# A four-layer graph network on one core: one-hot rows moved to ScalarE, edge offsets gathered in two places, the count in four pieces

## The chip, the cores and the metric

The kernel runs on one core of one Trainium2 chip. The metric is the device time of one execution in microseconds (us). Engines are named as in the profile: PE is TensorE (PEld its weight load), DVE is VectorE, ACT is ScalarE, POOL is GpSimd, SP is SyncE.

## What is computed

A graph with 3125 nodes (32 features each) and 100000 edges goes through four layers. Each layer normalises the node features, passes messages along the edges and adds the sums at the nodes.

```python
edge_index = jnp.stack([src, dst])
h = jnp.maximum(_layernorm(x, axis=-1), 0.0)
x = x + _L0_gnn_ref(h, edge_weight, edge_attr_3, edge_index, ...)   # spherical-harmonic messages, summed at dst
h = jnp.maximum(_layernorm(x, axis=-1), 0.0)
x = x + _L1_gnn_ref(h, edge_index, edge_attr_3, ...)                # three spline convolutions
h = jnp.maximum(_layernorm(x, axis=-1), 0.0)
x = x + _L2_gnn_ref(h, edge_attr_2, ..., edge_index)                # nine kernels per edge, summed at dst
h = jnp.maximum(_layernorm(x, axis=-1), 0.0)
x = x + _L3_gnn_ref(h, node_vec1, L3_gnn_W, L3_gnn_b, edge_index)   # masked sparse product
```

In the second layer a small network of two spline convolutions gives every node a vector `t` of three numbers, and the last convolution's positions are `clip(pseudo + t[col] - t[row], 0, 1)`, with row = src and col = dst.

## The kernel before

Edges lie in tiles of 128, one edge per partition, and the tiles in groups. The stages follow one another as blocks; all engines meet between two blocks. A sum at the nodes is a matmul: the messages are one operand and a one-hot row of each edge's node is the other, and PE adds in PSUM.

- **Ranking** (L271 to L463). The edges are sorted by blocks of 125 source nodes. DVE compares all 784 tiles with 25 block borders (L400), subtracts neighbours to one-hots (L401), and reduces them (L402). PE counts the one-hots with 200 matmuls of one column (L335). DVE reads the counts (L407), works out positions, and POOL scatters the edge records to `rec_tab` with 782 indirect DMAs (L294).
- **First spline pass** (L931 to L977): 102 groups of 8 tiles, two buffers. DVE makes `bask2` (L957), the one-hot rows `local` (L959, 8 x 125 columns) and `bask` (L962); PE multiplies (L974). ACT has nothing to do. A group's buffers are free when `scattered` says that PE is done with them.
- **Tables and local passes** `z2`/`e2` and `z3`/`e3`: a table block (L1074) multiplies the node features by all kernels on PE, copies out of PSUM on DVE and ACT and writes the table by DMA; a local pass (L770) gathers rows of it with POOL and adds at the source nodes.
- **First layer's edge pass** `e0` (the function `edge_phase`, L607, called at L1430 with `on_act` = 4 and `on_act_s` = 6). 102 groups of 8 tiles. POOL gathers for each group 8 tiles of `h0_tab` and 8 of `t_tab` (L643). DVE runs `message` of group g+1, then `split` of group g, and so on in turn. `message` (L1374) copies the gathered rows (L1388), multiplies them by the radial weights from PSUM (L1396, L1400, four pairs of tiles), reduces (L1406, L1407) and ends with L1424; it also adds `t[dst]` (L1422) and subtracts `t[src]` (L1423) in `att3`. `split` (L652) makes the residual of the bf16 split (L655), the narrow one-hots (L658), the wide one-hot rows of 782 columns for tiles 4 to 7 (L661), and the stationary operands of tiles 0 and 1 (L666). ACT makes the hidden layer (L1354), the middle part (L700) of group g, the high part (L686) of g+1, the wide rows of tiles 0 to 3 with a square and a Relu each (L692, L695), and then places the operands of tiles 2 to 7 with 24 small activations (L708). PE runs the radial matmuls of group g+2 (L1364) and then the scatter of group g (L745, 48 matmuls), in that order; the scatter waits at its third tile for all of ACT's placing (L740, L741).
- **Block behind `e0`** (L1437 to L1468): PE and DVE add the sums to X and normalise; PE transposes the result (L880); DVE clips `att3` (L1464), works out the spline weights (L544 to L574) and copies the transposed features (L884). The `z3` table follows.

Of the kernel before, what the change touches and what calls it, by code (L numbers as in the profile page):

```python
# [15 lines left out]
BF16 = mybir.dt.bfloat16  # L16
FP16 = mybir.dt.float16
I32 = mybir.dt.int32
ALU = mybir.AluOpType
# [13 lines left out]
C = 32  # L33
# [24 lines left out]
def build(nc, A, out):  # L58
    with ExitStack() as ctx:
# [39 lines left out]
        idx1s, idx1d = idx1[:, 0:TE], idx1[:, TE:2 * TE]  # L99
        basis = sb("basis", [EP, TE * 9])  # L100
        unit = basis[:, 0:TE * 5].rearrange("p (t k) -> p t k", k=5)
        basis8 = basis[:, 0:TE * 8].rearrange("p (t k) -> p t k", k=8)
        basis9 = basis[:, :].rearrange("p (t k) -> p t k", k=9)
        rec = basis[:, 0:T * REC].rearrange("p (t k) -> p t k", k=REC)
# [166 lines left out]
        with nc.Block() as block:  # L271
# [57 lines left out]

            @block.tensor  # L330
            def _(pe):
                pe.wait_ge(s["counted"], 1)
                for k in range(NB):
                    for b in range(NT):
                        mm = pe.matmul(ps[0:LB, 0, k * NT + b:k * NT + b + 1], onehot[:, k * LB:(k + 1) * LB, b], ones[:, 0:1],  # L335
                                       start=True, stop=True, skip_group_check=True)
                mm.then_inc(s["counted"], 1)
                pe.wait_ge(s["copied"], 1)
                pe.matmul(ps[0:LB, 1, 0:NB * NT], tri[0:LB, 0:LB], counts.rearrange("p k b -> p (k b)"), start=True, stop=True)
                pe.matmul(ps[0:EP, 2, 0:NB * NT], ones[0:LB, :], counts.rearrange("p k b -> p (k b)"), start=True, stop=True  # L340
                          ).then_inc(s["summed"], 1)
                pe.wait_ge(s["loaded"], 16)
                for c in range(CHUNKS):
                    if c >= 4:
                        pe.wait_ge(s["read"], c - 3)
                    out_ = ps[:, 4 + c % 4, 0:SIDE * NT]
                    pe.matmul(out_, tri, onehot[:, SIDE * c:SIDE * c + SIDE, :].rearrange("p t b -> p (t b)"), start=True, stop=False,
                              skip_group_check=True)
                    pe.matmul(out_, bc(ident[0:CHUNKS, c:c + 1], [CHUNKS, EP]), base_rows, start=False, stop=True, skip_group_check=True
                              ).then_inc(s["ranked"], 1)  # L350
                for c in range(CHUNKS):
                    pe.wait_ge(s["local_d"], c + 1)
                    for k in range(SIDE):
# [29 lines left out]
            def _(v):  # L383
# [16 lines left out]
                done(v.tensor_tensor(reached[:, :, 0:NT], bc(rec[:, :, 0:1], [EP, T, NT]), bc(steps[:, None, :], [EP, T, NT]), ALU.is_ge))  # L400
                v.tensor_tensor(onehot, reached[:, :, 0:NT], reached[:, :, 1:NT + 1], ALU.subtract).then_inc(s["counted"], 1)  # L401
# [4 lines left out]
                v.wait_ge(s["counted"], 2)  # L406
# [200 lines left out]
        def edge_phase(name, G, on_act, on_act_s, gathers, F, quad, rest, more):  # L607
# [25 lines left out]
            with nc.Block() as block:  # L633
                @block.gpsimd
                def _(gp):
                    for g in range(TE // G):
                        x = g % 2
                        if g >= 2:
                            gp.wait_ge(s[f"message{x}"], g // 2)
                        for key, table, idx, ng, run in gathers:  # L640
                            for k in range(G * ng):
                                here = g * G * ng + k
                                gp.indirect_dma_start(rows[key][:, x, k, :], None, table, bass.IndirectOffsetOnAxis(  # L643
                                    ap=idx[:, here:here + 1], axis=0)).then_inc(s[f"{key}{x}"], 16)

                @block.vector
                def _(v):
# [274 lines left out]
        local = carve(EP, [2, D1, P])  # L922
        bask = carve(EP, [2, D1, KN + 1])
        bask2 = carve(EP, [2, D1, 25])
        assert at[0] <= TE * 9
        at[0] = after_hats
        w1last = carve(KN + 1, [128])
# [3 lines left out]
        with nc.Block() as block:  # L931
# [10 lines left out]
            def _(gp):  # L942
                gp.iota(last_i, [[0, 1]], base=0, channel_multiplier=1).then_inc(s["number"], 1)

            @block.vector
            def _(v):
                v.memset(bask[:, :, :, KN:KN + 1], 1.0)
# [5 lines left out]
                with v.Fori(0, PAIRS1) as i:  # L953
                    for x in range(2):
                        here = bass.ds((2 * i + x) * D1, D1)
                        v.wait_ge(s[f"scattered{x}"], i + 1)
                        v.tensor_tensor(bask2[:, x].rearrange("p g (a b) -> p g a b", b=5), bc(hats[:, here, 0, :, None], [EP, D1, 5, 5]),  # L957
                                        bc(hats[:, here, 1, None, :], [EP, D1, 5, 5]), ALU.mult).then_inc(s["products"], 1)
                        v.tensor_tensor(local[:, x], bc(iota_n[:, None, :], [EP, D1, P]),  # L959
                                        bc(srcl[:, here][:, :, None], [EP, D1, P]), ALU.is_equal).then_inc(s[f"onehot{x}"], 1)  # L960
                        v.wait_ge(s["products"], 2 * i + (x + 1))
                        v.tensor_tensor(bask[:, x, :, 0:KN].rearrange("p g (a b) -> p g a b", b=5), bc(bask2[:, x, :, :, None], [EP, D1, 25, 5]),  # L962
                                        bc(hats[:, here, 2, None, :], [EP, D1, 25, 5]), ALU.mult).then_inc(s[f"message{x}"], 1)

            @block.tensor
            def _(pe):
                zero_blocks(pe, (s["scattered0"], s["scattered1"]))
                with pe.Fori(0, PAIRS1) as i:
                    for x in range(2):
                        to = offsets(pe, (2 * i + x) * D1, D1)  # L970
                        pe.wait_ge(s[f"onehot{x}"], i + 1)
                        pe.wait_ge(s[f"message{x}"], i + 1)
                        for k in range(D1):
                            mm = pe.matmul(flat[0:KN + 1, bass.ds(to[k], P)], bask[:, x, k, :], local[:, x, k, :], start=False, stop=False,  # L974
                                           skip_group_check=True)
                        mm.then_inc(s[f"scattered{x}"], 1)
                close_blocks(pe)  # L977
# [96 lines left out]
        def table_block(name, F, z_tab, more_v=None):  # L1074


            halves = F == 64
# [26 lines left out]
            with nc.Block() as block:  # L1104
                s = table_sems

                outs = ("out_a", "out_v")

                @block.sync
                def _(sp):  # L1110
# [119 lines left out]
        with nc.Block() as block:  # L1230
# [49 lines left out]
            def _(v):  # L1280
# [40 lines left out]
                v.wait_ge(s["mix"], 1)  # L1321
                v.scalar_tensor_tensor(m2[:, 0], w11[:, :, :, 0], PATH_11_0, m2[:, 0], ALU.mult, ALU.add)

        def layer0(env):
            s, name, G, PAIRS = env["s"], env["name"], env["G"], env["PAIRS"]
            x16 = carve(EP, [G, 16])
# [47 lines left out]
            def message(v, env, x, i):  # L1374
                g = 2 * i + x
                n = [0]
                per = 7

                def done(ins):
                    ins.then_inc(s["products"], 1)  # L1380
# [23 lines left out]
                for b in range(3):  # L1404
# [23 lines left out]
            env.update(sp=sp_prog, a_first=hidden, v_begin=v_begin, pe_first=radial, message=message)  # L1428
# [7 lines left out]
        spline_tmp = (carve(EP, [TE, 3]), carve(EP, [TE, 3]), carve(EP, [TE, 3, 2]), carve(EP, [TE, 2, 2]), carve(EP, [TE]))  # L1436
        with nc.Block() as block:  # L1437
            vec_norm, sca_norm = layer_norm(1)
            s = {k: sem("n0_" + k) for k in ("sum", "turned", "features", "spline")}

            @block.sync
            def _(sp):
# [16 lines left out]
            def _(v):  # L1459
# [10 lines left out]
        table_block("z3", 32, z3_tab)  # L1470
        local_phase("e3", 8, z3_tab, idxz, 7 * 64, 32, spline_conv)


# [267 lines left out]
```

## Time and profile before

| | us |
|---|---|
| median of 3 runs | 9464.26 (9463.66 to 9482.48) |
| profiled execution | 9459.75 |
| its span | 9458.0 |

| engine | busy us | share |
|---|---|---|
| PE | 4792.2 | 51% |
| PE weight load | 3037.4 | 32% |
| DVE | 5653.2 | 60% |
| ACT | 4180.8 | 44% |
| POOL | 5689.9 | 60% |

The shares are means over stages that have little in common: in the ranking's scatter POOL works nearly alone, in the first spline pass POOL and ACT do nothing, in `e0` four engines work at once. So each stage is read by itself, from the busy time in its stretch, the list of waits, and the timeline of one or two groups. A name in square brackets behind an instruction is what ended the idle time before it. Durations are those of one execution.

### The profile page before, as it was taken

How to read it: one execution, taken by the hardware profiler on the slowest of the kernel's cores; microseconds unless marked ns; L12 is line 12 of the kernel's file. 1: busy time of each engine (PE TensorE's matmuls, PEld its weight loads, DVE VectorE, ACT ScalarE, POOL GpSimd, SP SyncE). 2: the span in 40 equal slices, each digit the busy share in tenths (PEclk: the TensorE clock that was granted, in tenths of full speed). 3: DMA queues.
4: the chain of work that ended last, by engine and by line, in shares of the span. 5: the costliest groups of instructions: out<-in, count | busy, mean ns of one | idle time of the engine just before them, and what ended most of it. 6: DMA issues, size and time to landing. Idle time of an engine off the chain costs nothing. (4 is left out here: it accounts for less than half of the span.)

```text
span 9458.0 us, 95018 instructions
## 1 busy us (share of the span) xinstructions
PE 4792.2 (51%) x22004; PEld 3037.4 (32%) x22011; DVE 5653.2 (60%) x9839; ACT 4180.8 (44%) x10474; POOL 5689.9 (60%) x5692
## 2 busy tenths in 40 slices
PE   6210036654333337777777777533335777743333
PEld 3210035543222223344343432222223444422222
DVE  6210088334999979999999974444447898920000
ACT  0760001333333326777777763333323777743332
POOL 3777700001777747777777750477774777757775
PEclk5555578777555557888888885555557999965655
DMA  1020000988777741111111116766662333320102
GB/s 34 4 36 6 4 18 17 294 287 277 244 243 244 244 119 20 21 20 21 20 21 20 21 19 231 219 175 171 173 161 81 107 108 107 107 25 14 14 14 12
DMA packets 344351, 939.23 MB, mean 99 GB/s; under 512 B 158215, under 2 KB 193247, under 8 KB 331252
## 3 DMA queue, kind: packets, MB, share of 16 engines
q0 software_dynamic: 260032, 608.93, 25.2%
q1 hardware_dynamic: 84232, 329.44, 11.0%
q14 instruction: 68, 0.56, 0.0%
q8 instruction: 19, 0.31, 0.0%
HBM read 647.58 MB, written 290.39 MB: 99 GB/s over the span
## 5 line engine op out<-in xcount | busy, mean ns | idle before, releaser
L793 POOL DMA_INDIRECT work<-z_tab,idxz x1632 | 1680.9, 1030 | 1908.1 <-SPq L784 1409.7
L745 PE MATMUL ps<-work 128*128 128x391 bf16 x9792 | 1921.0, 358 | 818.7 <-ACT work L708 692.0
L828 PE MATMUL ps<-work 128*64 128x125 f32 (+2 forms) x4896 | 1106.7, 415 | 2133.1 <-DVE work L1067 1460.6
L803 ACT ACTIVATE work<-iota_n,recs 128x125 bf16<-128x125 f32 x2448 | 753.0, 387 | 2100.0 <-PE ps L828 2047.9
L828 PEld LDWEIGHTS ps<-work 128*64 128x64 f32 (+2 forms) x4896 | 860.9, 190 | 2380.4 <-issue 2296.5
L745 PEld LDWEIGHTS ps<-work 128*128 128x128 bf16 x9792 | 1001.9, 105 | 1745.0 <-ACT work L708 757.2
L708 ACT ACTIVATE work<-work 128x96 bf16<-128x96 bf16 x4488 | 1211.6, 360 | 118.3 <-DVE work L673 115.0
L1060 DVE TENSOR_TENSOR work<-work,basis 128x512 f32<-128x512 f32 x1224 | 772.4, 693 | 719.3 <-DMA work<-z_tab,idxz 717.4
L643 POOL DMA_INDIRECT work<-zl_tab,idx x816 | 856.3, 1049 | 374.5 <-issue 263.2
L294 POOL DMA_INDIRECT rec_tab<-basis,idx x782 | 790.2, 1011 | 350.8 <-issue 246.5
L643 POOL DMA_INDIRECT work<-h_tab,idx x816 | 776.7, 952 | 349.4 <-issue 248.4
L793 POOL DMA_INDIRECT work<-y_tab,idx x816 | 769.9, 943 | 320.9 <-issue 248.4
L643 POOL DMA_INDIRECT work<-t_tab,idx x816 | 813.3, 997 | 248.7 <-issue 248.7
L1140 PE MATMUL ps<-work,nodeT 128*125 128x320 bf16 (+1 forms) x1750 | 617.0, 442 | 362.8 <-DVE work L1196 214.2
L1196 DVE COPY work<-ps 125x384 f32<-125x384 f32 x700 | 351.0, 552 | 573.6 <-DMA z_tab<-work 347.0
L1688 DVE TENSOR_SCALAR work<-deg_s 125x25 f32<-125x25 f32 x1 | 0.2, 180 | 1047.2 <-PEq L784 1047.2
L1065 DVE TENSOR_TENSOR work<-work 128x1024 f32<-128x1024 f32 x612 | 587.0, 959 | 21.1
L1174 ACT ACTIVATE work<-ps 125x384 f32<-125x384 f32 (+1 forms) x700 | 308.4, 502 | 604.9 <-DMA z_tab<-work 350.7
L1364 PE MATMUL ps<-work 65*128 65x384 f32 x1632 | 561.9, 498 | 26.7 <-DVE work L1400 22.1
L1400 DVE TENSOR_TENSOR work<-ps,work 128x384 f32<-128x384 f32 x816 | 524.2, 684 | 0.0
L692 ACT ACTIVATE work<-iota_h,dst_r 128x782 bf16<-128x782 f16 x510 | 480.1, 941 | 41.2
L1140 PEld LDWEIGHTS ps<-work,nodeT 128*125 x1750 | 300.8, 178 | 586.7 <-issue 270.0
(300 smaller groups left out, 6897.4 us busy)
## 6 DMA issues: line engine op xcount, KB each, us to landing
z_tab<-work SPq DMA_DIRECT2D x100, 1680.0 KB
z_tab<-work SPq DMA_DIRECT2D x100, 700.0 KB
work<-z_tab,idxz POOLq DMA_INDIRECT x1632, 3.9
work<-ew_tab SPq DMA_DIRECT2D x102, 256.0 KB
z_tab<-work SPq DMA_DIRECT2D x100, 195.0 KB
work<-h_tab,idx POOLq DMA_INDIRECT x816
work<-t_tab,idx POOLq DMA_INDIRECT x816, 2.4
work<-zl_tab,idx POOLq DMA_INDIRECT x816, 2.9
```

What stands on the lines that cost most here:

```text
L294: gp.indirect_dma_start(rec_tab, bass.IndirectOffsetOnAxis(ap=idx1s[0:rows, t:t + 1], axis=0), rec[0:rows, t, :], None).then_inc(moved, 16)
L643: gp.indirect_dma_start(rows[key][:, x, k, :], None, table, bass.IndirectOffsetOnAxis(ap=idx[:, here:here + 1], axis=0)).then_inc(s[f"{key ...
L708: o = a.activation(stat[:, x, 0:3, k, C * q:C * q + C], part[:, x, :, k, :][:, :, 0:C], ACT.Copy, scale=quad4[:, x, k, q:q + 1])
L745: mm = pe.matmul(ps[:, 2 * u + h, 0:HW], w, ohr[:, x, k, h * HW:(h + 1) * HW], start=False, stop=False, skip_group_check=True)
L793: gp.indirect_dma_start(rows[:, x, k, :], None, table, bass.IndirectOffsetOnAxis(ap=idx[:, g * G + k:g * G + k + 1], axis=0)).then_inc(s[f ...
L803: o = a.activation(square[:, x, k, :], iota_n[:, :], ACT.Square, bias=srcl[:, bass.ds(g * G + k, 1)], scale=-1.0)
L828: mm = pe.matmul(flat[0:F, bass.ds(to[k], P)], out_of(x, k), local[:, x, k, :], start=False, stop=False, skip_group_check=True)
L1060: o = v.tensor_tensor(prod[:, few, 4 * d1:4 * d1 + 4], rows[:, x, few, line * d1:line * d1 + 4 * F].rearrange("p g (k f) -> p g k f", k=4) ...
L1065: v.tensor_tensor(prod[:, :, 0:half], prod[:, :, 0:half], prod[:, :, half:2 * half], ALU.add).then_inc(s["products"], 1)
L1140: mm = pe.matmul(ps[0:P, c % BANKS, 0:(b - a) * F], hst[n][0:K, bass.ds(j * P, P)], wst[0:K, side[n], (25 * k0 + a) * F:(25 * k0 + b) * F] ...
L1364: mm = pe.matmul(ps[0:EP, 2 + 2 * b + k % 2, 0:384], hid[:, x, k * EP:(k + 1) * EP], w2mix, start=True, stop=True, skip_group_check=True)
L1400: o = v.tensor_tensor(prod2[:, k], bc(rad[:, t, 256:384].rearrange("p (r c) -> p r c", c=8)[:, :, None, :], [EP, 16, 3, 8]), bc(f1[:, k].r ...
```

## The change

It has four parts. (1) In `e0` `on_act` is 5 and not 4: ACT makes five of the eight wide one-hot rows, DVE three. (2) The gathers of `t_tab` leave `e0`'s groups: behind each group's 8 gathers POOL makes 6 of them into `t_dst`, free space in `basis`, and the last 204 run beside the `z3` table. The addition of L1422 leaves the message, and one over all tiles, the clip and the spline weights stand in a block of their own between the `z3` table and `e3`. (3) In the first spline pass ACT makes the one-hot rows of tiles 4 to 7 with squares and a Relu, DVE those of tiles 0 to 3, and PE waits for ACT's at tile 4. (4) In the ranking L400 and L401 run over four pieces of 196 tiles, and PE counts a piece as soon as it is there.

```diff
@@ ranking
-                pe.wait_ge(s["counted"], 1)
                 for k in range(NB):
+                    if k % 2 == 0:
+                        pe.wait_ge(s["counted"], k // 2 + 1)
...
+                for few in range(NB // 2):
+                    here = slice(2 * LB * few, 2 * LB * (few + 1))
+                    done(v.tensor_tensor(reached[:, here, 0:NT], bc(rec[:, here, 0:1], [EP, 2 * LB, NT]), bc(steps[:, None, :], [EP, 2 * LB, NT]),
+                                         ALU.is_ge))
+                    v.tensor_tensor(onehot[:, here], reached[:, here, 0:NT], reached[:, here, 1:NT + 1], ALU.subtract).then_inc(s["counted"], 1)
@@ first spline pass
+            @block.scalar
+            def _(a):
+                with a.Fori(0, PAIRS1) as i:
+                    for x in range(2):
+                        a.wait_ge(s[f"scattered{x}"], i + 1)
+                        for k in range(DV, D1):
+                            o = a.activation(square[:, x, k - DV, :], iota_n[:, :], ACT.Square,
+                                             bias=srcl[:, bass.ds((2 * i + x) * D1 + k, 1)], scale=-1.0)
+                        o.then_inc(s["squared"], 1)
+                        a.wait_ge(s["squared"], 2 * i + (x + 1))
+                        a.activation(local[:, x, DV:D1], square[:, x], ACT.Relu, bias=1.0, scale=-1.0).then_inc(s[f"onehot{x}"], 1)
...
-                        v.tensor_tensor(local[:, x], bc(iota_n[:, None, :], [EP, D1, P]),
-                                        bc(srcl[:, here][:, :, None], [EP, D1, P]), ALU.is_equal).then_inc(s[f"onehot{x}"], 1)
+                        v.tensor_tensor(local[:, x, 0:DV], bc(iota_n[:, None, :], [EP, DV, P]),
+                                        bc(srcl[:, bass.ds((2 * i + x) * D1, DV)][:, :, None], [EP, DV, P]), ALU.is_equal)
...
-                        pe.wait_ge(s[f"onehot{x}"], i + 1)
                         pe.wait_ge(s[f"message{x}"], i + 1)
                         for k in range(D1):
+                            if k == DV:
+                                pe.wait_ge(s[f"onehot{x}"], i + 1)
@@ first layer
+        EARLY = 6
+        SPLIT = EARLY * (TE // G0)
+        def gather_t(gp, tiles, landed):
+            for t in tiles:
+                gp.indirect_dma_start(t_dst[:, t, :], None, t_tab, bass.IndirectOffsetOnAxis(ap=idx1d[:, t:t + 1], axis=0)
+                                      ).then_inc(landed, 16)
...
-                v.wait_ge(s[f"t{x}"], 16 * G * i + 16 * G)
-                done(v.tensor_tensor(a3, a3, env["rows"]["t"][:, x], ALU.add))
...
+                       gp_more=lambda gp, g: gather_t(gp, range(EARLY * g, EARLY * g + EARLY), t_early))
-        edge_phase("e0", G0, 4, 6, (("h", h0_tab, idx1s[:, :], 1, C + 3), ("t", t_tab, idx1d[:, :], 1, 3)),
+        edge_phase("e0", G0, 5, 6, (("h", h0_tab, idx1s[:, :], 1, C + 3),),
                    32, dst_q, dst_r, layer0)
@@ behind it
-                v.tensor_scalar(att3, att3, 0.0, 1.0, ALU.max, ALU.min).then_inc(s["spline"], 1)
-                v.wait_ge(s["spline"], 1)
-                spline_weights(v, s["spline"], 1, att3, False, spline_tmp)
...
+        table_block("z3", 32, z3_tab, more_gp=lambda gp: gather_t(gp, range(SPLIT, TE), t_late))
+        with nc.Block() as block:
+            @block.vector
+            def _(v):
+                v.wait_ge(t_early, 16 * SPLIT)
+                v.wait_ge(t_late, 16 * (TE - SPLIT))
+                v.tensor_tensor(att3, att3, t_dst, ALU.add).then_inc(moved, 1)
+                v.wait_ge(moved, 1)
+                v.tensor_scalar(att3, att3, 0.0, 1.0, ALU.max, ALU.min).then_inc(moved, 1)
+                v.wait_ge(moved, 2)
+                spline_weights(v, moved, 2, att3, False, spline_tmp)
```

## Rows read from the trace of the kernel before

**Rows 1.** Busy us by stretch (e0, z3 table): PE, PEld, DVE, ACT, POOL, PEclk, DMA share, GB/s

```profile
3517.00:5665.00 2148.00, 1589.45 (x6557) 854.41 (x6555) 1993.38 (x3979) 1577.54 (x3578) 1590.02 (x1632) 0.82 0.13 21
5706.00:5990.00 284.00, 261.00 (x500) 89.25 (x500) 114.31 (x205) 108.80 (x205) 0.00 (x0) 0.50 0.80 278
```

**Rows 2.** List of waits, e0 from 3600 to 5600: total us, times, longest us

```profile
PE ps L745 <- ACT work L708: 507.3, 98, 5.5
ACT work L700 <- DVE work L655: 442.5, 98, 5.6
DVE work L1396 <- PE ps L1364: 20.2, 62, 0.5
```

**Rows 3.** Timeline, e0, two groups: start us, us, engine, line, tiles, count, idle before

```profile
4508.26 0.19 DVE L1422 TENSOR_TENSOR recs<-recs,work 128x24 f32 x1 [0.17 <-DVE work L1418]
4508.85 0.42 DVE L655 TENSOR_TENSOR work<-work 128x256 f32<-128x256 f32 x1
4509.64 1.42 DVE L661 TENSOR_SCALAR work<-iota_h,dst_r 128x782 bf16<-128x782 f16 x4
4513.86 0.95 ACT L692 ACTIVATE work<-iota_h,dst_r 128x782 bf16<-128x782 f16 x1
4515.84 0.95 ACT L692 ACTIVATE work<-iota_h,dst_r 128x782 bf16<-128x782 f16 x1
4524.23 8.10 PE L745 MATMUL ps<-work 128*128 128x391 bf16 x36 [5.20 <-ACT work L708]
4532.18 5.32 PE L1364 MATMUL ps<-work 65*128 65x384 f32 x16
4533.67 0.69 DVE L1396 TENSOR_TENSOR work<-ps,work 128x512 f32<-128x512 f32 x1
4549.83 0.42 DVE L655 TENSOR_TENSOR work<-work 128x256 f32<-128x256 f32 x1
```

**Rows 4.** The page's groups, POOL's gathers: busy, mean ns, idle before, releaser

```profile
L643 POOL DMA_INDIRECT work<-t_tab,idx x816 | 813.3, 997 | 248.7 <-issue 248.7
L643 POOL DMA_INDIRECT work<-h_tab,idx x816 | 776.7, 952 | 349.4 <-issue 248.4 <-POOLq L1230 101.1
```

**Rows 5.** Busy us by stretch, where a burst of L745 starts; columns as in rows 1

```profile
4524.60:4525.40 0.80, 0.80 (x4) 0.39 (x3) 0.80 (x1) 0.71 (x1) 0.72 (x1) 0.50 0.23 22
```

**Rows 6.** Timeline, ranking

```profile
43.73 20.58 DVE L400 TENSOR_TENSOR work<-basis,work 128x19600 bf16<-128x19600 f32 x1
75.44 20.56 DVE L402 TENSOR_REDUCE idxz<-work 128x784 f32<-128x19600 bf16 x1
75.58 40.17 PE L335 MATMUL ps<-work 128*98 128x1 bf16 x200 [40.31 <-DVE work L401]
115.86 0.37 DVE L407 CAST work<-ps 98x200 bf16<-98x200 f32 x1 [17.62 <-PE ps L335]
```

**Rows 7.** First spline pass: by line, by group, timeline; ACT's rows are of e2

```profile
L957 DVE TENSOR_TENSOR work<-work x102: 358/365/369, 1303.5 to 1568.5; 128x200 f32 x102
...
L1060 DVE TENSOR_TENSOR work<-work,basis 128x512 f32<-128x512 f32 x1224 | 772.4, 693 | 719.3 <-DMA work<-z_tab,idxz 717.4 <-issue 1.8
L959 DVE TENSOR_TENSOR work<-iota_n,recs 128x1000 f32<-128x1000 f32 x102 | 121.8, 1194 | 0.0
...
1404.26 2.02 PE L974 MATMUL ps<-work 128*126 128x125 f32 x16 [0.48 <-DVE work L962]
...
2322.80 1.25 ACT L803 ACTIVATE work<-iota_n,recs 128x125 bf16<-128x125 f32 x4
2324.61 1.25 ACT L803 ACTIVATE work<-iota_n,recs 128x125 bf16<-128x125 f32 x4
```

**Rows 8.** Timeline, the block behind e0

```profile
5671.80 4.41 PE L880 MATMUL ps<-ident,H 125*32 125x125 f32 x25 [7.85 <-DVE H L535]
5681.57 2.71 DVE L558 TENSOR_TENSOR work<-work 128x2448 f32<-128x2448 f32 x1
5701.75 3.27 DVE L884 COPY nodeT<-ps 32x3000 f32<-32x3000 f32 x1
```

More of the change, by code:

```diff
@@ L101, in build @@
         unit = basis[:, 0:TE * 5].rearrange("p (t k) -> p t k", k=5)
+        t_dst = basis[:, TE * 5:TE * 8].rearrange("p (t k) -> p t k", k=3)
         basis8 = basis[:, 0:TE * 8].rearrange("p (t k) -> p t k", k=8)
@@ L399, in _ @@
                 done(v.tensor_copy(tri, tri_f))
-                done(v.tensor_tensor(reached[:, :, 0:NT], bc(rec[:, :, 0:1], [EP, T, NT]), bc(steps[:, None, :], [EP, T, NT]), ALU.is_ge))
-                v.tensor_tensor(onehot, reached[:, :, 0:NT], reached[:, :, 1:NT + 1], ALU.subtract).then_inc(s["counted"], 1)
+                for few in range(NB // 2):
[3 more added lines that the diff above has]
+                    v.tensor_tensor(onehot[:, here], reached[:, here, 0:NT], reached[:, here, 1:NT + 1], ALU.subtract).then_inc(s["counted"], 1)
                 done(v.tensor_reduce(idxz[:, 0:T].bitcast(F32), reached[:, :, 0:NT], AX.X, ALU.add))
@@ L404, in _ @@
                 done(v.tensor_tensor(rec[:, :, 1], rec[:, :, 0], blocks, ALU.add))
-                v.wait_ge(s["counted"], 2)
+                v.wait_ge(s["counted"], NB // 2 + 1)
                 v.tensor_copy(counts.rearrange("p k b -> p (k b)"), ps[0:LB, 0, 0:NB * NT]).then_inc(s["copied"], 1)
@@ L644, in _ @@
                                     ap=idx[:, here:here + 1], axis=0)).then_inc(s[f"{key}{x}"], 16)
+                        if "gp_more" in env:
+                            env["gp_more"](gp, g)
                 @block.vector
@@ L924, in build @@
         bask2 = carve(EP, [2, D1, 25])
+        DV = D1 // 2
+        square = carve(EP, [2, D1 - DV, P], BF16)
         assert at[0] <= TE * 9
@@ L1072, in build, with table_block @@
                                                "placed_v", "stored0", "stored1", "stored2", "stored3")}
-        def table_block(name, F, z_tab, more_v=None):
+        def table_block(name, F, z_tab, more_v=None, more_gp=None):
             halves = F == 64
@@ L1107, in table_block, with _ @@
                 outs = ("out_a", "out_v")
+                if more_gp:
+                    @block.gpsimd
+                    def _(gp):
+                        more_gp(gp)
                 @block.sync
@@ L1322, in _ @@
                 v.scalar_tensor_tensor(m2[:, 0], w11[:, :, :, 0], PATH_11_0, m2[:, 0], ALU.mult, ALU.add)
+        EARLY = 6
+        SPLIT = EARLY * (TE // G0)
+        t_early, t_late = sem("t_early"), sem("t_late")
+        def gather_t(gp, tiles, landed):
+            for t in tiles:
+                gp.indirect_dma_start(t_dst[:, t, :], None, t_tab, bass.IndirectOffsetOnAxis(ap=idx1d[:, t:t + 1], axis=0)
+                                      ).then_inc(landed, 16)
         def layer0(env):
@@ L1376, in message @@
                 n = [0]
-                per = 7
+                per = 6
                 def done(ins):
@@ L1426, in message @@
                 assert n[0] == per
-            env.update(sp=sp_prog, a_first=hidden, v_begin=v_begin, pe_first=radial, message=message)
-        edge_phase("e0", G0, 4, 6, (("h", h0_tab, idx1s[:, :], 1, C + 3), ("t", t_tab, idx1d[:, :], 1, 3)),
+            env.update(sp=sp_prog, a_first=hidden, v_begin=v_begin, pe_first=radial, message=message,
+                       gp_more=lambda gp, g: gather_t(gp, range(EARLY * g, EARLY * g + EARLY), t_early))
+        edge_phase("e0", G0, 5, 6, (("h", h0_tab, idx1s[:, :], 1, C + 3),),
                    32, dst_q, dst_r, layer0)
@@ L1435, in build @@
         wst = carve(128, [2, KN * 32], BF16)
-        spline_tmp = (carve(EP, [TE, 3]), carve(EP, [TE, 3]), carve(EP, [TE, 3, 2]), carve(EP, [TE, 2, 2]), carve(EP, [TE]))
         with nc.Block() as block:
             vec_norm, sca_norm = layer_norm(1)
-            s = {k: sem("n0_" + k) for k in ("sum", "turned", "features", "spline")}
+            s = {k: sem("n0_" + k) for k in ("sum", "turned", "features")}
             @block.sync
@@ L1463, in _ @@
                 vec_norm(v)
-                v.tensor_scalar(att3, att3, 0.0, 1.0, ALU.max, ALU.min).then_inc(s["spline"], 1)
-                v.wait_ge(s["spline"], 1)
-                spline_weights(v, s["spline"], 1, att3, False, spline_tmp)
                 v.wait_ge(s["features"], 1)
                 copy_features(v, nodeT)
-        table_block("z3", 32, z3_tab)
+        table_block("z3", 32, z3_tab, more_gp=lambda gp: gather_t(gp, range(SPLIT, TE), t_late))
+        at[0] = 0
+        spline_tmp = (carve(EP, [TE, 3]), carve(EP, [TE, 3]), carve(EP, [TE, 3, 2]), carve(EP, [TE, 2, 2]), carve(EP, [TE]))
+        with nc.Block() as block:
+            moved = sem("n3_moved")
+            @block.vector
[7 more added lines that the diff above has]
+                spline_weights(v, moved, 2, att3, False, spline_tmp)
         local_phase("e3", 8, z3_tab, idxz, 7 * 64, 32, spline_conv)
```

## The prediction

> **How I read it.** First the page's busy times: no engine is above 60%, so nothing bounds the whole kernel, and each stage has a limit of its own. The change touches four stages, and I priced each from its own stretch. The largest is the first layer's edge pass (`e0`): 102 groups of 8 edge tiles, 2148 us [rows 1]. There DVE is busy 93%, PE 74% and ACT 73% of the time.
>
> **What bounds `e0` now.** The list of waits of its steady part (98 groups) shows three lines [rows 2]. ACT idles 4.5 us in every group before it may convert the residual of L655 (442.5 us over 98). PE idles 5.2 us in every group until ACT has ended L708, the placing of the stationary operands. DVE waits for PE's radial matmuls (L1364) in 62 cases, 20.2 us in all. Read alone, the first line says that ACT has room for another row. The second says that ACT's last step is what PE waits for, so I followed that chain through the timeline [rows 3]. DVE starts the residual of group g at 4508.85. ACT makes four wide one-hot rows, one each 1.98 us (4513.86 and 4515.84 are the third and fourth), then places; PE may start the last 36 of the group's 48 matmuls only then (L740 and L741 order it: `placed` is waited for at k = 2), at 4524.23. They end at about 4532.2, and only then, since PE works in order, come the radial matmuls of group g+3 at 4532.18. DVE's product L1396 needs their first pair and starts 1.49 us later, at 4533.67. From there DVE runs without a gap to the residual of group g+2 at 4549.83. That is a closed loop over two groups: 24.82 us from residual to L1396, 16.16 us from L1396 to the next residual but one, 40.98 us, so 20.49 us a group. POOL gives about the same: it waits for nothing but its own issue gap of 0.305 us, and 8 gathers of 0.952 us and 8 of 0.997 us with their gaps are 20.5 us [rows 4]. DVE without its 0.2 us of waiting gives 20.3. Three limits lie within 0.2 us of each other. Lifting one or two gives nearly nothing, and lengthening the third costs at once.
>
> **Part 1, e0.** Fifth row on ACT: +1.98 us in front of the placing, on the loop. What cover it has: ACT's 4.5 us idle lies after the placing and before the next residual, so it hides nothing from PE; it only keeps ACT itself from becoming the bound (16.0 + 2.0 = 18.0 us a group). DVE makes three rows instead of four: 0.36 us less (L661) [rows 3], but these rows lie behind the residual and off the loop. The addition of L1422 leaves the message, which is on the loop: 0.19 us, with its gap 0.22 us. Two gathers of 16 leave POOL's group, 2.6 us, and POOL would need 17.9 us; that limit is gone. So 40.98 + 1.98 - 0.22 = 42.74 us for two groups, 21.37 us a group, against 20.48 now (40.96 for two): +0.89 us. PE's clock is the unknown. When the 36 matmuls start the granted clock is 0.50, that is 1.2 GHz, and in the stage 0.82 in the mean [rows 1, 5]; the level fell while PE waited for ACT. PE now waits 0.9 us longer in each group, so some more of the 36 may run at the low level. One costs 0.16 us more there: 8.10 us for 36 is a mixture of two paces, and 391 columns take 0.163 us at 2.4 GHz and twice that at 1.2. None more is one end. Six more in two groups, +0.5 us a group, is the other end of the likely case. I take two more in two groups, +0.15, since the wait grows by a sixth only: 21.52 us a group, +1.04 x 98 = +102 us. Behind the last message two groups are left on ACT alone: 2 x 1.98 = +4 us. Together **+106 us** (bounds +91 to +139).
>
> **Part 2, the ranking.** L400 and L401 run over all 784 tiles before PE may count (L335 starts at 75.58, takes 40.2 us, and DVE waits 17.6 us for it before L407) [rows 6]. In four pieces the first is there after a quarter of 31.7 us, so PE starts near 51.7 and ends near 92, always behind DVE, whose pieces take 7.9 us against PE's 10. DVE then is the bound: the same 31.7 us plus three pairs of small gaps (0.3 us), L402's 20.6 us, and L403 and L404. L407 starts right behind them, at about 98.7 in place of 115.86. All that follows waits for it, and POOL's scatter, which starts with the first indices, bounds the stage to its end. **-17 us** (-16 to -17.4).
>
> **Part 3, the first spline pass.** 102 groups from 1303.5 to 1568.5, 2.62 us each; PE works 2.02 us on a group and waits 0.48 us or more for DVE's L962 [rows 7]. DVE gives half of L959's 1000 elements to ACT. The trace has no 500-element form on DVE; the same kind of operation with 512 elements took 0.693 us and the whole one 1.194, so 0.50 us go, and DVE's group is 2.12 us. ACT needs 1.81 us for four squares and a Relu, which is 4 rows as here [rows 7]; nothing else runs on it in this stage. It is waited for only at k = 4, half a group later. PE's own 2.02 us and its register loads are late next, with two buffers between: DVE's 2.1 us, PE's 2.0 us and two semaphores make 4.3 us for two groups. I take 2.18 us: 102 x 0.44 = **-45 us** (2.10 to 2.33 a group: -53 to -30).
>
> **Part 4, the moved weights and gathers.** In the block behind `e0` PE's transposes (L880) start at 5671.80, as the normalised features are there, and end at 5676.2; the copy that needs them, L884, starts only at 5701.75, since DVE is at the spline weights until then [rows 8]. Without them it starts 25.5 us earlier. Behind the `z3` table DVE's work of that stretch, 30.0 us, comes back with nothing beside it, plus one addition of 2448 elements, 2.7 us like L558's [rows 8], plus a block change, some 0.5 us: +33.2. Net +8. The 204 gathers left over take 204 x 1.30 = 265 us on POOL [rows 4], from the block's start, and the block lasts 284 us with PE at work for 261 [rows 1]. They end before it does, by some 15 us. But the DMA engines are at 0.80 there; if the gathers slow the table or land late, up to 15 us come on top. I take +3. **+11 us** (+8 to +23).
>
> **Sum.** -17 - 45 + 11 + 106 = +55 us on the profiled execution's 9459.75 us (its span is 9458.0): 9514.8. The median of the runs is 4.5 us above that execution; I don't add it whole, since its three runs spread more than that. Forecast **9515 us**.
>
> **The rivals.**
> A. *ACT's idle time is real room.* If the 4.5 us before L700 took up the row, as a reading of [rows 2] by its first two engines suggests, the loop wouldn't bind and DVE would: 20.3 - 0.22 - 0.36 = 19.7 us a group, 0.78 x 98 = -76 us, and the sum is 9459.75 - 17 - 45 + 11 - 76 + 4 = 9337, faster. It decides if PE's waiting for L708 had slack of over 1.98 us before L1396. Against it: that slack was 0 where DVE waits for L1364 and L1396 follows L1364 by the same 1.49 us. Chance 4%.
> B. *The period stays.* Something else may hold e0 near 20.48 us, for instance PE's burst meeting the high clock earlier and giving back 1.8 us in two groups. Then 9459.75 - 17 - 45 + 11 + 4 = 9413, faster. For it: by the two paces some 13 of the 36 matmuls run at the low level, so there are 2 us to be had. Against: PE waits longer than before, not less. 6%.
> C. *A part of that.* Half of the loop's growth is given back: +44 us less, 9471, within 0.2% of 9464 (19 us, about what a measurement can tell from no change). 4%.
> D. *The burst runs at the low clock throughout.* All 36 matmuls at 1.2 GHz are 11.8 us in place of 8.0, +1.9 us a group more, 186 us over the 98, of which 15 are in the forecast: up to 9686. Against: the clock came up within 4 us in every burst, and the burst itself hasn't changed. 7%.
> The Trainium skill (TensorE: Matmul & The Clock Gate, "HAM oscillation — how this bites in real kernels") says that a pause between bursts of matmuls takes the clock down again, so that each burst starts slow, and by that rule a longer pause speaks against this change and for D or the upper end. The trace agrees as far as it goes: 5.2 us of waiting, then 0.50 at the burst's start.
> E. *Part 3 gives little* because PE with its register loads is the bound at 2.4 us: 9459.75 + 78 = 9538. It is inside the range and not counted by itself.
>
> **Chances and range.** The forecast's case 79%, A 4, B 6, C 4, D 7. Its own range, from the bounds: +91 - 17 - 53 + 8 = +29 and +139 - 16 - 30 + 23 = +116, 9489 to 9576. The whole range leaves out A, B, most of D and the last of the upper bounds: 9470 to 9562. Faster by over 0.2%: A and B, 10%. Within: C, 4%. Slower: 86%.
>
> **What would show it.** In e0: groups of 21.4 to 21.7 us; PE's wait for L708 near 6 us; DVE waiting for L1364 in all groups, 1.5 to 2 us each; POOL waiting for messages. In the ranking: L407's counterpart near 98.7 with no wait for PE. In the spline pass: groups of 2.1 to 2.3 us. Behind the z3 table: a stretch of 33 us on DVE alone. The forecast is wrong if e0's groups are under 21 us, or if z3 grows by more than 15 us.

## The result and the profile after

| | us |
|---|---|
| median of 4 runs | 9531.82 (9520.62 to 9535.14) |
| kernel before, same chip, 4 runs | 9463.96 (9460.40 to 9482.48) |
| ratio | 1.0076, 95% interval 1.0061 to 1.0091 |
| profiled execution, its span | 9535.14, 9533.4 |

The change costs 68 us by the medians and 75.4 us by the two profiled spans. Laid out by stage, from the first instruction that marks each stage in both traces:

| stage | forecast | after minus before |
|---|---|---|
| ranking (to the first zero matmul) | -17 | -17.6 |
| first spline pass (to its last matmul) | -45 | -37.7 |
| `z2`, `e2`, up to `e0`: nothing changed | 0 | -7.2 |
| `e0`, first gather to the transposes | +106 | +84.0 |
| block behind `e0` | -25.5 | -24.5 |
| `z3`, last `nodeT` copy to last PSUM copy | +3 | +24.2 |
| behind `z3`, to the first gather of `e3` | +33.2 | +35.8 |
| `e3` and the rest: nothing changed | 0 | +18.4 |

The two untouched stretches move between any two kernels here: the one from the spline pass to `e2` lasts 733 to 750 us in the traces of this study, and the one from the first gather of `e3` to that of the next pass 1193 to 1222. So +11 of the 75 us belong to no step.

**e0 after.** Busy time in its stretch and in the table's, columns as in rows 1:

```profile
3455.00:5687.00 2232.00, 1589.85 (x6555) 854.22 (x6555) 1941.01 (x3776) 1761.48 (x3782) 1371.05 (x1428) 0.85 0.13 20
5717.00:6010.00 293.00, 262.62 (x500) 89.33 (x500) 103.49 (x201) 99.11 (x203) 186.98 (x198) 0.50 0.87 267
```

ACT is busier, DVE and POOL less, PE does the same work in 84 us more, and its granted clock is no lower than in [rows 1] (0.82). The waits from 3600 to 5600, as in [rows 2]:

```profile
PE ps L752 <- ACT work L715: 566.2, 94, 8.1
POOL work L648 <- DVE work L1459: 368.4, 94, 5.9
ACT work L707 <- DVE work L662: 316.0, 94, 5.3
DVE work L1433 <- PE ps L1401: 155.8, 94, 3.6
```

PE waits 6.0 us a group for ACT's placing, not 5.2. POOL, which waited for nothing, now waits 3.9 us a group for the message. The last line decides: DVE now waits for the radial matmuls in every group, 1.66 us each, where it was 0.3 us in 62 of 98. ACT still idles 3.4 us a group. The timeline of a piece, as in [rows 3]:

```profile
4499.76 8.40 PE L752 MATMUL ps<-work 128*128 128x391 bf16 x35
4502.60 0.42 DVE L662 TENSOR_TENSOR work<-work 128x256 f32<-128x256 f32 x1
4508.00 5.32 PE L1401 MATMUL ps<-work 65*128 65x384 f32 x16
4509.49 0.69 DVE L1433 TENSOR_TENSOR work<-ps,work 128x512 f32<-128x512 f32 x1 [3.05 <-PE ps L1401]
4519.94 8.70 PE L752 MATMUL ps<-work 128*128 128x391 bf16 x36 [4.61 <-ACT work L715]
4542.69 7.60 PE L752 MATMUL ps<-work 128*128 128x391 bf16 x36 [6.87 <-ACT work L715]
```

L1433 starts 1.49 us behind the first radial matmul, as before, but after 3.05 us of standing still. The bursts now differ: in this stretch two of 8.70 us follow two of 7.60, 16.3 for two on average, where each took 8.10. The length of PE's wait alone doesn't set them: behind 4.61 us stands a burst of 8.70, behind 6.87 one of 7.60.

A "us a group", here and below, is the time from the first to the last start of the copy that opens a message, over the 101 groups between (before, after, and e7, a run described below):

```profile
L1388 DVE COPY work<-work x102: 188/203/355, 3528.4 to 5599.5; 128x64 f32<-128x64 f32 x102
L1425 DVE COPY work<-work x102: 180/199/273, 3465.9 to 5614.7; 128x64 f32<-128x64 f32 x102
L1430 DVE COPY work<-work x102: 180/198/252, 3472.5 to 5536.3; 128x64 f32<-128x64 f32 x102
```

**Ranking and first spline pass after**, as in [rows 6, 7]:

```profile
51.11 40.17 PE L337 MATMUL ps<-work 128*98 128x1 bf16 x200 [16.29 <-DVE work L406]
98.12 0.37 DVE L412 CAST work<-ps 98x200 bf16<-98x200 f32 x1
...
1394.98 0.37 DVE L978 TENSOR_TENSOR work<-work 128x200 f32 x1 [0.43 <-PE ps L996]
1395.27 0.67 DVE L980 TENSOR_TENSOR work<-iota_n,recs 128x500 f32<-128x500 f32 x1
1395.86 1.19 DVE L983 TENSOR_TENSOR work<-work 128x1000 f32<-128x1000 f32 x1
1397.18 4.00 PE L996 MATMUL ps<-work 128*126 128x125 f32 x32 [0.48 <-DVE work L983]
```

The counts are there before DVE asks for them, without a wait, at 98.12. In the pass DVE waits for PE (0.43 us) and PE for DVE (0.48): a closed loop over two buffers, 2.25 us a group.

**Behind e0 after.** The transposed features are copied at once [rows 8]. Behind the table the weights stand alone:

```profile
5693.26 5.39 PE L887 MATMUL ps<-ident,H 125*32 125x125 f32 x25 [7.85 <-DVE H L540]
5698.69 3.27 DVE L891 COPY nodeT<-ps 32x3000 f32<-32x3000 f32 x1 [5.49 <-PE ps L887]
...
6009.33 0.56 DVE L1223 COPY work<-ps 125x384 f32<-125x384 f32 x1 [0.55 <-PE ps L1167]
6018.61 2.71 DVE L1514 TENSOR_TENSOR recs<-recs,basis 128x2448 f32<-128x2448 f32 x1 [8.73 <-PEq L1126]
6050.82 0.58 DVE L579 CAST idxz<-work 128x816 int32<-128x816 f32 x1
6052.57 0.94 POOL L800 DMA_INDIRECT work<-z_tab,idxz  x1 [82.53 <-SPq L791]
```

The surprise is the table itself. Its copies wait for its own stores, from 5690 to 6015; in the trace of before no such wait is listed there:

```profile
ACT work L1201 <- DMA z_tab<-work: 167.4, 85, 6.1
DVE work L1223 <- DMA z_tab<-work: 151.2, 78, 6.0
```

### The profile page after: what moved, and what is told of

It is laid out like the page before. It is cut to its first block and busy times, and to the rows that moved or that the text cites. A ratio compares the mean times of both kernels' runs of the same rounds, so it can differ in the third digit from the quotient of the medians.

```text
span 9533.4 us, 96164 instructions
## 1 busy us (share of the span) xinstructions
PE 4798.5 (50%) x22010; PEld 3040.5 (32%) x22011; DVE 5550.3 (58%) x9642; ACT 4554.5 (48%) x11188; POOL 5691.9 (60%) x5692
## 5 line engine op out<-in xcount | busy, mean ns | idle before, releaser
L800 POOL DMA_INDIRECT work<-z_tab,idxz x1632 | 1701.4, 1043 | 1551.5 <-SPq L791 1054.6
L1358 POOL DMA_INDIRECT basis<-t_tab,idx x816 | 777.5, 953 | 348.2 <-issue 254.4
L699 ACT ACTIVATE work<-iota_h,dst_r 128x782 bf16<-128x782 f16 x612 | 576.7, 942 | 54.7
L1401 PE MATMUL ps<-work 65*128 65x384 f32 x1632 | 560.2, 497 | 21.1 <-DVE work L1437 17.2
L702 ACT ACTIVATE work<-work 128x782 bf16<-128x782 bf16 x612 | 523.5, 855 | 19.5
```

The lines of the kernel that those rows point to most:

```text
L699: a.activation(square, iota_h[:, :], ACT.Square, bias=rest[:, bass.ds(g * G + k, 1)], scale=-1.0).then_inc(s["squared"], 1)
L800: gp.indirect_dma_start(rows[:, x, k, :], None, table, bass.IndirectOffsetOnAxis(ap=idx[:, g * G + k:g * G + k + 1], axis=0)).then_inc(s[f ...
L1358: gp.indirect_dma_start(t_dst[:, t, :], None, t_tab, bass.IndirectOffsetOnAxis(ap=idx1d[:, t:t + 1], axis=0)).then_inc(landed, 16)
```

## The experiments

Every ratio is against the kernel before, run on the same chip beside it. Two theories on `e0`: **Loop**, what stands ahead of the placing on ACT lengthens the circle ACT, PE's burst, radial matmuls, DVE; and **Load**, it is the sum of ACT's work.

**The fifth row alone, and all but it.** `e1_four_rows` is the changed kernel with

```diff
-        edge_phase("e0", G0, 5, 6, (("h", h0_tab, idx1s[:, :], 1, C + 3),),
+        edge_phase("e0", G0, 4, 6, (("h", h0_tab, idx1s[:, :], 1, C + 3),),
```

> The changed kernel with four wide rows on ACT in e0, as before; all else as changed. Theory L (the fifth row lengthens the closed loop residual, ACT's rows, placing, PE's burst, radial matmuls, product): e0's group falls from 21.28 to 20.3 to 20.5 us, since the loop (20.4 a group without L1422) and DVE are left, e0 gets some 84 us shorter, and the whole comes out at 9448 us (9430 to 9465). Theory G (the slower e0 comes from the gathers, that is from POOL now starting late, when DVE's message ends): e0 stays above 21 us a group and the whole above 9500 us.

`e2_only_five_rows` is the kernel before with the 4 of L1430 made 5.

> The kernel before with five wide rows on ACT in e0 and nothing else. Theory L: the loop is 1.98 us longer for two groups and keeps L1422, 21.3 to 21.6 us a group, e0 +85 to +110 us and the whole 9550 to 9575 us. Theory G: without the moved gathers the row hides in ACT's 4.5 us of idle time, and the whole stays at 9464 us within 20.

| | median us | ratio (95%) | `e0` us | us a group |
|---|---|---|---|---|
| before | | 1 | 2154.6 | 20.51 |
| changed | 9531.8 | 1.0076 (1.0061 to 1.0091) | 2238.6 | 21.28 |
| e1 | 9428.4 | 0.9973 (0.9964 to 0.9983) | 2148.1 | 20.45 |
| e2 | 9577.5 | 1.0136 (1.0119 to 1.0153) | 2267.6 | 21.56 |

Waits from 3600 to 5450, first of e1, then of e2:

```profile
ACT work L707 <- DVE work L662: 403.5, 90, 4.6
POOL work L648 <- DVE work L1459: 267.0, 90, 3.2
```

```profile
PE ps L745 <- ACT work L708: 519.2, 86, 8.1
DVE work L1396 <- PE ps L1364: 141.7, 84, 3.5
POOL work L643 <- DVE work L1424: 114.4, 71, 3.6
```

The row is the loss: +113 us in `e0` by itself, and without it the rest of the change is a gain. Both wholes lie just outside what was expected (e1 9428.4 for 9430 to 9465, e2 9577.5 for 9550 to 9575). The other part of the change in `e0`, POOL's lighter list and the shorter message, gives 6.5 us alone (e1) but 29 where the row binds (2267.6 to 2238.6).

**Order or load on ACT.** `e7_fifth_row_after_placing` keeps five rows and makes the fifth behind the placing; `e4_place_after_two` makes two ahead and three behind. PE takes the tiles in that order (shown for e4; e7 has 4 in place of the 2):

```diff
+            ahead = 2 if name == "e0" else on_act
...
-                            onehots(x, i)
+                            onehots(x, i, range(0, ahead))
...
+                            onehots(x, i, range(ahead, on_act))
...
-                        for k in range(G):
+                        for k in [*range(0, ahead), *range(on_act, G), *range(ahead, on_act)]:
```

> The changed kernel, five rows on ACT, but ACT makes two of them, then places, then makes the other three; PE multiplies tiles 0, 1, then 5, 6, 7, then 2, 3, 4. Theory L: the burst starts some 6 us earlier against the residual, the loop falls to 18.4 us a group and DVE binds at 19.6 to 19.8; e0 gets 1.5 to 1.65 us a group shorter, 155 to 165 us, and the whole comes out at 9372 us (9360 to 9395). Theory S (ACT's share of the work is what counts, not its place): nothing changes, 9532 us within 15.

> The changed kernel with ScalarE's steps in another order in the first layer's pass: four rows, then the placing of the spline one-hots, then the fifth row, and TensorE's tile of that row last. ScalarE does as much work as in the changed kernel. Theory Loop: what costs is the fifth row ahead of the placing (1.1 us of the loop that goes over ScalarE's placing, TensorE's burst and back). Behind it the row is free, and a group takes 20.4 us as with four rows: the pass 85 us shorter, the whole 9440 us (9425 to 9455). Theory Load: what costs is ScalarE's five rows in any order: 21.3 us a group, 9532 us.

e7: 9446.1, ratio 0.9988 (0.9979 to 0.9998), 20.43 us a group. e4: 9373.3, ratio 0.9917 (0.9900 to 0.9933), 19.83 us a group, `e0` 2083.2 us. The waits of e4 from 3600 to 5450:

```profile
PE ps L1406 <- DVE work L1442: 272.0, 93, 3.6
POOL work L649 <- DVE work L1464: 224.2, 93, 2.9
ACT work L709 <- DVE work L663: 162.8, 93, 2.2
```

Loop holds, Load falls: ACT does the same work in all three, and moving 1.98 us from ahead of the placing to behind it (e7) takes off 0.84 us a group, all that the row had cost. Both wholes fell where Loop had them. In e4 the wait for L1401's counterpart is gone and everything waits for DVE: 19.83 us is DVE's own time, near the 19.7 that rival A had worked out for a loop that doesn't bind.

**The clock.** `e5_filler` gives PE something to do while it waits:

```diff
                             if on_act_s and k == GV:
+                                if name == "e0":
+                                    for _ in range(30):
+                                        pe.matmul(ps[:, 0, 0:HW], zeros[:, 0:128], zeros[:, 0:HW], start=False, stop=False,
+                                                  skip_group_check=True)
                                 pe.wait_ge(s["placed"], 2 * i + (x + 2))
```

> The changed kernel, with 30 more matmuls in each group of the first layer's pass, of zeros against 391 columns of zeros, added to the first accumulator bank just ahead of TensorE's wait for the placed one-hots (566.2 us over 94 groups in the stretch 3600 to 5450, 6.0 us each). At the full clock they last an estimated 30 x 0.166 = 5.0 us, less than that wait. Theory Clock: TensorE's burst behind the wait is long because it starts at the granted clock 0.50 after the idle stretch. With work in the gap it starts at 1.00, 36 matmuls take an estimated 6.0 us instead of 8.4 to 8.7, the loop is some 1 to 1.2 us a group shorter until VectorE's own 19.8 us a group bind: 20.0 to 20.3 us a group, the pass 100 to 120 us shorter, the whole 9417 us (9405 to 9440). Theory Order: the low clock is not what the loop waits on, or the added matmuls themselves run at 0.50 (10 us) and push the burst back: 9530 us or more.

9442.7, ratio 0.9985 (0.9975 to 0.9994), 20.47 us a group, `e0` 2152.1. Busy time by stretch and, below it, the timeline of e5:

```profile
3600.00:5450.00 1850.00, 1672.39 (x8485) 957.17 (x8486) 1722.77 (x3340) 1557.44 (x3340) 1216.77 (x1265) 0.99 0.12 20
```

```profile
4526.79 5.14 PE L750 MATMUL ps<-zeros 128*128 128x391 bf16 x30
4533.81 6.20 PE L756 MATMUL ps<-work 128*128 128x391 bf16 x36 [1.88 <-ACT work L715]
```

The granted clock is 0.99, and the burst takes 6.20 us, not 8.70 or 7.60. That shortened the group by 0.81 us of the 1 to 1.2 expected, and the whole came out just above its 9405 to 9440: the clock at the burst's start is on the loop. In the changed kernel itself, though, the longer wait took no more from it: 0.83 before and 0.86 after over 3600 to 5450. The Trainium skill (TensorE: Matmul & The Clock Gate, "HAM oscillation — how this bites in real kernels") has each burst behind a long enough pause start at the lower clock; e5 agrees, with 0.99 once the pause holds work.

**What parts 2 and 3 are worth.** `e6_ranking_and_spline` is the kernel before with those two parts only.

> The kernel before with the ranking in pieces and the first spline pass's one-hots half on ScalarE, and nothing else of the change: four rows in the first layer's pass, the gathers and the spline weights where they were. Theory Sum: both parts give here what they gave in the changed kernel, 17.2 us in the ranking (zero matmul 1299.7 to 1282.5) and 38 us in the pass, so 55 us less than before, ratio 0.9942, about 9399 us (9390 to 9412). The kernel with four rows that had the whole change otherwise ran at 0.9973, so the moved gathers and weights would be a loss of some 30 us by themselves. Theory Elsewhere: the moved gathers cost nothing net, and this kernel stands at 0.9973 too, 9428 us.

9418.6, ratio 0.9963 (0.9949 to 0.9976), 37 us less, outside its 9390 to 9412. The trace has the two stages as in the changed kernel (the spline pass ends at 1520.7, not 1573.0) and `e0` at 2154.6 as before; by stages that is 52 us. The two profiled spans are 47.8 us apart (9458.0 and 9410.2), the medians 37; what took the rest isn't shown. Against e1 the moved gathers and weights cost 0.10% or 10 us; the intervals overlap, so between Sum and Elsewhere this doesn't decide.

**The table.** Three theories in turn: that any gathers beside it slow its stores, that only the filling's do, and that it is the row which the filling reads. `e3_all_gathers_in_pass` makes all eight of a group in `e0` (`EARLY = 8`, nothing given to the table block).

> The changed kernel with all 816 gathers of t_tab in e0, 8 a group, and none beside the z3 table. Theory D (the 204 gathers take DMA time from a table that is near its DMA limit; in the changed kernel its copies waited 318 us for stores, before not at all): the table's copies take 262 us again in place of 285, and the whole is 23 us shorter, 9509 us (9500 to 9515); e0 doesn't change, as POOL needs 20.5 us of 21.28 a group. Rival: the table's 23 us come from elsewhere (its start behind another block, the state of HBM); then 9532 us. If POOL's 20.5 us bind e0 by starting only when a message ends, e0 gets longer and the whole is above 9540 us.

`e8_place_after_two_714` is e4 with `EARLY = 7`, so that 102 stay.

> The kernel that placed after two rows (19.83 us a group, ratio 0.9917), with seven instead of six of GpSimd's eight t gathers a group moved into the first layer's pass, so that 102 instead of 204 stand beside the third table. GpSimd's fifteen gathers and its two additions then take an estimated 19.2 us a group, just under VectorE's 19.8. Theory Room: the pass keeps 19.8 us a group and the table loses 12 instead of 24 us of what the 204 gathers cost it: 9361 us (9352 to 9372), ratio 0.990. Theory Full: GpSimd binds, since its additions wait for VectorE in each group: 20.3 us a group or more, the pass 50 us longer, 9410 us.

With none the table takes 268.1 us again, as before, so it is the gathers; the whole of e3 gained less (1.0062 for 1.0076, intervals that overlap), as its `e0` took 5.8 us more than the changed kernel's. With 102 the table was no shorter than with 204 (300.6 and 289.6 us), and the whole, 9375.3 us, missed its 9352 to 9372. The rate of the DMA engines in the changed kernel's table block, first early, then in the last of the gathers, from 5760 to 5800 and from 5940 to 5980 (share of the 16 engines' time; q0 is POOL's queue):

```profile
q1 hardware_dynamic: 2241, 11.64, 88.7%
q0 software_dynamic: 1029, 0.05, 3.1%
...
q1 hardware_dynamic: 1331, 6.88, 44.1%
q0 software_dynamic: 843, 0.04, 40.9%
```

A packet of the gathers takes 0.031 x 16 x 40 / 1029 = 0.019 us early and 0.409 x 16 x 40 / 843 = 0.31 us late. The late ones belong to the last 34 of the 816 tiles. They hold only filling (816 x 128 = 104448 places for 100000 edges), with index 0. Three runs take other tiles for the table block,

```diff
-                       gp_more=lambda gp, g: gather_t(gp, range(EARLY * g, EARLY * g + EARLY), t_early))
+                       gp_more=lambda gp, g: gather_t(gp, range(LATE + EARLY * g, LATE + EARLY * g + EARLY), t_early))
...
-        table_block("z3", 32, z3_tab, more_gp=lambda gp: gather_t(gp, range(SPLIT, TE), t_late))
+        table_block("z3", 32, z3_tab, more_gp=lambda gp: gather_t(gp, range(0, LATE), t_late))
```

and one keeps number and order but lets the filling's tiles read with another tile's indices:

```diff
-... bass.IndirectOffsetOnAxis(ap=idx1d[:, t:t + 1], axis=0)
+... bass.IndirectOffsetOnAxis(ap=idx1d[:, t % 782:t % 782 + 1], axis=0)
```

> The changed kernel with the same 204 gathers of t beside the third table, but those of the first 204 edge tiles instead of the last 204; the first layer's pass takes tiles 204 to 815. In the kernel with 102 gathers there the table was no shorter than with 204 (300.6 and 292.3 us, against 268.1 with none), and the stores ran at 300 GB/s beside most gathers and at 133 only in the last 30 us of them, where the gathers' packets took 52% of the DMA engines' time for 582 packets. The last 34 of the 816 tiles hold the filling behind the 100000 edges (816 x 128 = 104448), whose places are all alike. Theory Filling: it is the filling's gathers alone that slow the stores, so the table takes 268 to 272 us, the whole 9509 us (9500 to 9520), ratio 1.006; the filling's gathers of t fall into the pass's last groups, as before, and cost nothing there. Theory Number: any 204 gathers cost the stores 24 us: 9532 us.

> The kernel that placed after two rows (9373 us, ratio 0.9917, third table 289.6 us), with the first 204 edge tiles' gathers beside the table instead of the last. Theory Filling: the table takes 268 to 272 us, the whole 9352 us (9343 to 9362), ratio 0.9895. Theory Number: 9373 us as without it.

> The same with seven of eight t gathers a group in the pass and the first 102 tiles' beside the table (with the last 102 there: 9375 us, third table 300.6 us, pass 19.86 us a group). Theory Filling: the number of ordinary gathers beside the table does not matter, so the table takes 268 to 271 us here too and the whole is the same as with six, 9352 us (9340 to 9362). Theory Number: half as many gathers cost half, so that this kernel is 10 us or more shorter than the one with six.

> The changed kernel with its 204 gathers of t beside the third table in the same order and number, but each of the last 34 edge tiles, which hold only filling (its index is 0 in all 128 places, so that every descriptor reads row 0 of t), gathers with the index column of one of the first 34 tiles instead. The filling counts for nothing in the result, so nothing else changes. Theory Row: the last gathers are slow because 128 descriptors at a time read one row. Then the stores keep their pace to the end, the table takes 277 us, as with the first 204 tiles there (276.8), against 292.3, and the whole is 9517 us (9505 to 9528). Theory End: it is the last stretch of a long row of gathers that is slow, whatever it reads: 292 us, 9532.

| kernel | gathers beside `z3` | table us | median us | ratio (95%) |
|---|---|---|---|---|
| before | none | 268.1 | | 1 |
| e3 | none | 268.1 | 9512.3 | 1.0062 (1.0046 to 1.0079) |
| changed | last 204 | 292.3 | 9531.8 | 1.0076 (1.0061 to 1.0091) |
| e12 | last 204, filling reads other rows | 276.2 | 9512.3 | 1.0049 (1.0032 to 1.0065) |
| e9 | first 204 | 276.8 | 9527.1 | 1.0069 (1.0052 to 1.0086) |
| e4 | last 204 | 289.6 | 9373.3 | 0.9917 (0.9900 to 0.9933) |
| e10 | first 204 | 277.0 | 9367.7 | 0.9896 (0.9879 to 0.9912) |
| e8 | last 102 | 300.6 | 9375.3 | 0.9923 (0.9909 to 0.9936) |
| e11 | first 102 | 268.2 | 9367.3 | 0.9894 (0.9878 to 0.9911) |

The queues of e12 from 5940 to 5980:

```profile
q1 hardware_dynamic: 2210, 11.48, 89.3%
q0 software_dynamic: 922, 0.05, 2.7%
```

and its table's copies by line, with first and last start (5994.7 - 5718.5 = 276.2; in the changed kernel 6009.3 - 5717.0):

```profile
L1223 DVE COPY work<-ps x700: 544/547/559, 1592.9 to 5994.7; 125x384 f32<-125x384 f32 x175
L1223 DVE COPY nodeT<-work x5: 960/966/968, 1582.1 to 5718.5; 32x3128 bf16<-32x3128 bf16 x3, 64x3128 bf16<-64x3128 bf16 x2
```

Theory Row holds: with the same number of gathers, in the same places, reading other rows alone takes 16 of the 24 us away. The other 8 or 9 are the price of 204 ordinary gathers; the first 102 cost nothing that shows. Theory Filling had the table at 268 to 272 with the first 204, which was too low. Only e12's whole fell inside its band. The other three medians are 5 to 8 us below their counterparts', but the kernel before stood at 9468.1 us beside them, and at 9464.0, 9453.8 and 9455.8 beside the counterparts, so the ratios are the fairer measure: 0.0007, 0.0021 and 0.0029 lower, 7, 20 and 27 us, beside 16, 13 and 32 us in the table. Each pair's intervals touch or overlap, so the gain is shown in the stage and not in the whole. Why 102 last ones cost more than 204 (e8) stays open. Beside the filling PE was busy only 31.6 us of the 50 from 5673 on. A further part lies behind it, where POOL has nothing left to issue: e8's stores (first line; the last number is GB/s) stay below the rate of e11's (second line), and PE waits a little where it doesn't in e11:

```profile
5773.00:5823.00 50.00, 47.27 (x91) 16.07 (x90) 17.68 (x35) 16.12 (x35) 0.00 (x0) 0.50 0.88 284
5770.00:5820.00 50.00, 50.00 (x97) 17.13 (x96) 19.96 (x39) 18.13 (x38) 0.00 (x0) 0.50 0.89 307
```

Both e10 and e11 beat the kernel before by about 1%, as e4 and e8 do; their intervals overlap.

## Why the prediction was right or wrong

- **The sign and the bound of e0: right.** ACT's idle time was no room, and the row went onto the loop. e7 shows that it is the row's place and not its work. For two groups at a fixed clock the prediction had 42.74 us; the trace has 42.55.
- **e0's size: +84, not +106**, just under its bound of 91. The step that missed is "two more in two groups, +0.15": PE did wait longer, 6.0 us for 5.2, but no more matmuls ran at the lower clock than before (8.15 us a burst on average for 8.10). That is 0.15 x 98 = 15 us; the loop's 42.55 for 42.74 is 9 more, and the tail behind the last message, 6 us for 4, takes 2 back. Rival B's idea, that the burst can come at the full clock, is real (e5), but the change doesn't bring it about.
- **Ranking: right** (-17.6 for -17; L412 at 98.12 for 98.7).
- **Spline pass: the mechanism right, the size -38 for -45**, within its bounds. The mis-sized term is "I take 2.18 us": 2.25, with DVE's half row at 0.67 us for 0.69. The two buffers' circle costs 0.07 us a group more. Rival E (PE at 2.4) didn't come.
- **Block behind e0 and weights behind z3: right in kind**, -24.5 for -25.5 and +35.8 for +33.2. The missing 2.6 us are the block's change. From the last copy's end to DVE's start pass 8.7 us and from DVE's end to the first gather 1.2, 9.9 together, where one change of blocks took 6.9 (5988.7 to 5995.5 in the trace of before); the prediction had added 0.5 for it.
- **The z3 table: wrong.** "I take +3", bound +15, measured +24.2: more than the 15 us that the prediction had named as a sign of being wrong. The step was right to look at the DMA engines' share of 0.80 and priced the gathers by POOL's time. Their packets' time depends on the rows that they read, which the busy times of POOL don't show: POOL's gathers of filling were issued at the same pace. In the kernel before the same packets lay at the end of `e0`. There POOL's queue took 43.3% of the DMA engines' time from 5540 to 5600 (8.1% from 4500 to 4560, for as many packets), but stores took only 1.5%, and DVE waited twice for rows of `h`, 0.8 and 1.3 us.
- **The sum**: forecast +55; the touched stages give +64, the untouched ones +11. The median came out 17 us above the forecast and inside the range; an `e0` over-priced by 22 and a table under-priced by 21 cancelled, which was luck. Of the signs named, only the groups of `e0` fell outside (21.28 us for 21.4 to 21.7), beside the table.

## What to carry to other kernels

An engine's idle time is room only for work that stands behind its last step on the loop: ask who waits for that step, and try the order before the amount. When a wait names a closed circle over several engines, moving one step past the hand-over (e4) can give more than rebalancing work does. Before gathers are put beside a stage that lives on DMA, look at which rows they read, filling too, and at the time of a packet in both places.

## What the runs showed of the hardware that was not expected

- 128-row gathers of 12 bytes a row cost the DMA engines 0.019 us a packet when they read scattered rows, and 0.31 us when all read one row; e12 changed nothing but the rows, and the share of POOL's queue fell from 40.9% to 2.7%. A packet is some 50 bytes in both (843 of 0.04 MB and 922 of 0.05). The Trainium skill (DMA: Bandwidth & Descriptors, "Why small descriptors are slow (HBM only)") lays a small descriptor's price to fixed costs for each packet and its metadata. By that rule the filling's packets, of the same size, would cost what the others do; here the measurement decides, and the row read makes a factor of 16.
- TensorE's granted clock stayed at 0.50, that is 1.2 GHz, through the whole table, though PE was busy 262.62 of 293.00 us, and reached 0.99 in `e0` with 30 matmuls on zeros in each pause.
